# Layer normalisation on ScalarE, loads in order of need, and the query weight's low halves on VectorE

## The chip, the cores and the metric

One core of a Trainium2 chip runs the whole program in one launch. The metric is the device time of one execution in microseconds. Three timed runs of the kernel before gave 288.5, 288.61 and 289.27 us; the median is 288.61. The trace comes from one further execution, taken with the profiler on.

## The reference, cut to what matters

Eight samples of 128 tokens with 512 features (x) and a context of the same shape go through four steps, each of them a residual on a layer normalisation without weights:

```python
x = x + tanh(g_xattn[0]) * xattn0(ctx, ctx, layernorm(x))   # one head: softmax(LN(x) ctx^T / sqrt(128)) ctx
x = x + tanh(g_ffn[0])   * ffn0(layernorm(x), ...)          # x W0 + bias + LoRA of the sample + shared LoRA
x = x + tanh(g_xattn[1]) * xattn1(layernorm(x), ctx, ctx)   # 32 heads of 16, 8 key heads, rotary, Wq Wk Wv Wo
x = x + tanh(g_ffn[1])   * ffn1(layernorm(x), ...)          # x Wb + bias + 8 gated experts of rank 16
# layernorm(x) = (x - mean) / sqrt(var + 1e-5)
```

All inputs and the output are float32.

## The kernel before, in words

Each sample is one tile of 128 tokens on the partitions by 512 features, and all eight stay in the SBUF tile X. For the four large weights a product in float32 is made of three products of rounded parts: a value is split into a high half (a rounding copy on ScalarE) and a low half (value less high half), and high x high, low x high and high x low are added in PSUM (`split_products`, whose matmul is L251). Hence every weight and every transposed activation has a `..._hi` step on ScalarE and a `..._lo` step on VectorE or GpSimd. The other products are plain float32.

Five programs, one for each engine, run beside each other. Each is a list of calls in an order written out by hand, and waits on semaphores inside the calls. An engine works its list strictly in order: a call that waits holds back all calls behind it. The lists mix the samples and the four steps, so that TensorE works on one sample while the others are being normalised, copied and split.

A normalisation of layer 0 to 3 of sample s goes: `ln_moments` on VectorE (L1356, L1359: mean and variance), `ln_scale` on GpSimd (L817, L819: variance + eps, then to the power -0.5), `ln_normalize` on GpSimd (L827: (X - mean) x rstd for all 512 columns into one of two XN buffers, in the order of XN_ORDER), four transposes on TensorE (`normalized`, L243), and a copy on ScalarE (`xt0_copy` L1015 for layer 0, `transposed_hi` L964 for the others) with the low half on VectorE (`transposed_lo`, L1295) into one of three HT buffers, in the order of HT_ORDER.

Loads. SyncE issues x and the context of samples 0 to 3, the positions, the first FFN weight (w0) and the two bias rows; ScalarE issues the shared LoRA factors, the constants, LoRA A, the key and value weights and LoRA B, and only then begins to compute. The first FFN weight lands in the slots X[4:8]. The query weight (wq) takes the same slots once w0 has been split (`w0_lo`), and x of samples 4 to 7 takes them after `wq_lo`. The low halves of the query weight are made by `split_wq` on GpSimd, from L783. The LoRA B rows of the samples go through DRAM: `b_out` stores them, `lora_b_in` loads them for one sample each. SyncE's list then holds, in order: wq, b_out(0), lora_b_in(0), lora_b_in(1), b_out(1), output weight, expert weights, base weight (which waits for all stores of b_out), and then context and x of samples 4 to 7.

TensorE's list begins with the shared LoRA product (L260), normalises and scores samples 0 to 3, forms the LoRA factors (L268, L278), and only then computes keys and values of samples 0 to 2 (L309) and the first FFN product (`ffn0`). The tanh gate of the first attention is multiplied into the probabilities on VectorE (L1401), and `residual0` (L1370) is a plain addition.

Of the kernel before, what the change touches and what calls it, by code (L numbers as in the profile page):

```python
# [24 lines left out]
B = 8  # L25
# [19 lines left out]
HT_ORDER = (("XT1", 0), ("XT1", 1), ("XT1", 2), ("XT1", 3), ("XT2", 0), ("XT2", 1), ("XT1", 4), ("XT2", 2),  # L45
            ("XT1", 5), ("XT2", 3), ("XT1", 6), ("XT1", 7), ("XT2", 4), ("XT2", 5), ("XT2", 6), ("XT2", 7),
            ("CNT", 0), ("CNT", 1), ("CNT", 2), ("XT3", 0), ("CNT", 3), ("XT3", 1), ("CNT", 4), ("XT3", 2),
            ("CNT", 5), ("XT3", 3), ("CNT", 6), ("XT3", 4), ("CNT", 7), ("XT3", 5), ("XT3", 6), ("XT3", 7))

XN_ORDER = ((0, 0), (0, 1), (0, 2), (0, 3), (1, 0), (1, 1), (1, 2), (1, 3), (2, 0), (2, 1), (0, 4), (0, 5), (0, 6),  # L50
            (0, 7), (1, 4), (2, 2), (2, 3), (1, 5), (1, 6), (1, 7), (2, 4), (2, 5), (2, 6), (2, 7), (3, 0), (3, 1),
# [4 lines left out]
def build(nc, x, cc, pos, consts, gbias_rows, lora_a, lora_b, as_rows, bs_rows, w0, wq, wo, wb, w_kv, w_ag, w_mb, out):  # L56
    with ExitStack() as stack:
# [6 lines left out]
        def sems(name, n):  # L64
# [53 lines left out]
        rstd = sb("rstd", [B, 1])  # L118
        smx = sb("smx", [B, 4])
# [21 lines left out]
        b_stored = sem("b_stored")  # L141
# [8 lines left out]
        ln_stats, ln_var, ln_eps, ln_rstd, xn_ready, resid = (  # L150
            sems(n, 4) for n in ("ln_stats", "ln_var", "ln_eps", "ln_rstd", "xn_ready", "resid"))
# [66 lines left out]
        def _(pe):  # L218
# [236 lines left out]
            shared_into_w0((0, 1, 2, 3))  # L455
            normalized(0, 0, 4)
            scores0(0, 5)
            normalized(0, 1, 6)
            scores0(1, 7)
            normalized(0, 2, 4)  # L460
            context0(0, 0)
            scores0(2, 1)
            normalized(0, 3, 2)
            context0(1, 3)
            scores0(3, 6)
            lora_b_of_samples(0, 5)
            context0(2, 4)
            normalized(1, 0, 7)
            lora_b_of_samples(1, 0)
            context0(3, 2)  # L470
            normalized(1, 1, 1)
            lora_a_of_samples(0, 3)
            lora_a_of_samples(1, 6)
            lora_a_of_samples(2, 4)
            lora_a_of_samples(3, 2)
            keys_values(0, 7)
            keys_values(1, 1)
            keys_values(2, 3)
            lora_down(0, 5)
            ffn0(0, 0)  # L480
            lora_down(1, 6)
            ffn0(1, 4)
            lora_up(0)
            normalized(1, 2, 2)
            normalized(1, 3, 7)
            lora_up(1)
            keys_on_rows(0, 5)
            keys_on_rows(1, 1)
            keys_values(3, 3)
            lora_down(2, 6)  # L490
            ffn0(2, 0)
            normalized(2, 0, 4)
            lora_down(3, 2)
            ffn0(3, 7)
            normalized(0, 4, 5)
            queries(0, 6)
            scores0(4, 1)
            lora_up(2)
            normalized(2, 1, 2)
            lora_up(3)  # L500
            context0(4, 3)
            queries_to_rows(0, 4)
            normalized(0, 5, 5)
            queries(1, 6)
            scores0(5, 1)
            normalized(0, 6, 0)
            scores_for_max(0, 0, (7, 2, 3, 5))
            scores0(6, 4)
            normalized(0, 7, 0)
            context0(5, 1)  # L510
            normalized(1, 4, 6)
            scores0(7, 7)
            normalized(2, 2, 0)
            scores_for_max(0, 1, (2, 3, 5, 6))
# [772 lines left out]
        def _(dve):  # L1287
# [513 lines left out]
```

## Time and profile before

| | |
|---|---|
| median of three runs | 288.61 us |
| profiled execution | 287.27 us, of which the span from first to last instruction is 285.5 us |
| TensorE busy | 257.4 us, 90% |
| VectorE busy | 181.8 us, 64% |
| GpSimd busy | 145.9 us, 51% |
| ScalarE busy | 106.8 us, 37% |
| TensorE clock granted, mean | 0.974 |
| moved by DMA | 19.66 MB |

The page of the profile gives for each engine its busy time, and in 40 equal slices of 7.1 us how busy it was, the clock that TensorE was granted and what the DMA engines moved. In the tables PE is TensorE's matmuls and PEld its weight loads, DVE is VectorE, ACT ScalarE, POOL GpSimd, SP SyncE; a q behind the name means the engine's queue of instructions such as DMA issues. Matmuls are pipelined and their ends modelled.

### The profile page before, as it was taken

How to read it: one execution, taken by the hardware profiler on the slowest of the kernel's cores; microseconds unless marked ns; L12 is line 12 of the kernel's file. 1: busy time of each engine (PE TensorE's matmuls, PEld its weight loads, DVE VectorE, ACT ScalarE, POOL GpSimd, SP SyncE). 2: the span in 40 equal slices, each digit the busy share in tenths (PEclk: the TensorE clock that was granted, in tenths of full speed). 3: DMA queues.
4: the chain of work that ended last, by engine and by line, in shares of the span. 5: the costliest groups of instructions: out<-in, count | busy, mean ns of one | idle time of the engine just before them, and what ended most of it. 6: DMA issues, size and time to landing. Idle time of an engine off the chain costs nothing.

```text
span 285.5 us, 5193 instructions
## 1 busy us (share of the span) xinstructions
PE 257.4 (90%) x1872; PEld 188.0 (66%) x1872; DVE 181.8 (64%) x456; ACT 106.8 (37%) x239; POOL 145.9 (51%) x162
## 2 busy tenths in 40 slices
PE   2429999995997979999998999999999999999995
PEld 0416487584775658766666767676766867788883
DVE  1167696335388866786868783678775855557562
ACT  2041551151252211237464436344365168221420
POOL 3727899667699998937220206143091050405600
PEclk9999999888699979999999999999999999999999
DMA  7994002897110000000000000000000101000011
GB/s 269 419 398 151 2 1 94 293 354 292 39 57 0 0 28 3 28 2 0 2 0 2 2 1 2 1 2 2 0 1 2 39 0 41 0 37 2 37 73 73
DMA packets 7080, 19.66 MB, mean 69 GB/s; under 512 B 912, under 2 KB 1168, under 8 KB 6288
## 3 DMA queue, kind: packets, MB, share of 16 engines
q1 hardware_dynamic: 6192, 16.28, 15.4%
q10 hardware_dynamic: 864, 3.06, 2.7%
q8 instruction: 15, 0.25, 0.3%
q14 instruction: 9, 0.07, 0.1%
HBM read 16.19 MB, written 3.15 MB: 68 GB/s over the span
## 4 chain that ended last, share of the span: by engine, by line
PE 65%; POOL 11%; DMA 11%; DVE 6%; SPq 3%; issue 2%; POOLq 0%
PE bank L251 30%; PE bank L243 11%; DMA X<-in_x 8%; POOL XN L827 7%; PE bank L407 6%; PE bank L392 5%; PE bank L372 4%; PE bank L309 3%; DMA b_dram<-PT 3%; PE bank L301 2%; POOL wb_s L783 1%; POOL rstd L819 1%; SPq L723 1%; PE bank L395 1%; PE bank L294 1%
## 5 line engine op out<-in xcount | busy, mean ns | idle before, releaser
L827 POOL TENSOR_SCALAR XN<-X,mv,rstd 128x512 f32<-128x512 f32 x32 | 66.5, 2080 | 4.7 <-PE bank L243 2.2
L817 POOL TENSOR_TENSOR ve<-mv,const 128x1 f32<-128x1 f32 x32 | 6.9, 214 | 78.4 <-DVE mv L1359 74.3
L1075 ACT ACTIVATE PT<-bank 128x512 f32<-128x512 f32 x64 | 33.1, 604 | 30.9 <-PE bank L395 30.9
L1447 DVE TENSOR_REDUCE NM<-bank 128x4 f32<-128x512 f32 x64 | 39.6, 681 | 7.7 <-PE bank L372 7.6
L964 ACT ACTIVATE HT<-bank 128x512 fp32r<-128x512 f32 x32 | 18.9, 599 | 45.5 <-PE bank L243 45.5
L243 PE MATMUL bank<-const,XN 128*128 128x128 f32 x128 | 21.9, 300 | 10.3 <-POOL XN L827 10.3
L1356 DVE BATCH_NORM_STATS2 stats<-X 128x6 f32<-128x512 f32 x32 | 22.0, 687 | 13.7 <-DMA X<-in_x 13.4
L243 PEld LDWEIGHTS bank<-const,XN 128*128 128x128 f32 x128 | 16.3, 153 | 18.1 <-POOL XN L827 9.6
L251 PE MATMUL bank<-wq_s,HT 128*128 128x512 f32 x96 | 27.9, 446 | 0.0
L1295 DVE TENSOR_TENSOR HT<-bank,HT 128x512 fp32r<-128x512 f32 x32 | 21.5, 683 | 9.0 <-ACT HT L964 8.9
L251 PE MATMUL bank<-w_s,HT 128*128 128x512 f32 x96 | 24.1, 399 | 0.0
L251 PE MATMUL bank<-wo_s,HT 128*128 128x512 f32 x96 | 24.0, 400 | 0.0
L251 PE MATMUL bank<-wb_s,HT 128*128 128x512 f32 x96 | 24.0, 398 | 0.0
L251 PEld LDWEIGHTS bank<-wq_s,HT 128*128 128x128 f32 x96 | 20.0, 216 | 4.4
L251 PEld LDWEIGHTS bank<-wb_s,HT 128*128 128x128 f32 x96 | 17.9, 188 | 4.8 <-issue 0.4
L834 POOL TENSOR_TENSOR X<-X,gbias 128x512 f32<-128x512 f32 x16 | 20.4, 1283 | 0.7
L251 PEld LDWEIGHTS bank<-wo_s,HT 128*128 128x128 f32 x96 | 17.6, 188 | 4.2
L251 PEld LDWEIGHTS bank<-w_s,HT 128*128 128x128 f32 x96 | 17.4, 188 | 3.6
L819 POOL TENSOR_TENSOR rstd<-ve,const 128x1 f32<-128x1 f32 x32 | 17.9, 560 | 2.5
L294 PE MATMUL bank<-CC,xt 128*128 128x128 f32 x64 | 11.5, 337 | 6.4 <-ACT xt L1015 6.4
L372 PEld LDWEIGHTS bank<-KBD,QN 32*128 32x128 f32 x384 | 12.5, 184 | 7.1 <-issue 7.0
L309 PE MATMUL bank<-wkv,CC 128*128 128x256 f32 x64 | 16.3, 403 | 0.9 <-DVE a_hl L1295 0.9
(134 smaller groups left out, 444.5 us busy)
## 6 DMA issues: line engine op xcount, KB each, us to landing
CC<-in_cc SPq DMA_DIRECT2D x8, 512.0 KB, 9.7
X<-in_x SPq DMA_DIRECT2D x8, 256.0 KB, 9.5
out<-X SPq DMA_DIRECT2D x8, 256.0 KB, 2.0
b_st<-b_dram SPq DMA_DIRECT2D x24, 64.0 KB
PT<-in_lora_a ACTq DMA_DIRECT2D x1, 1024.0 KB, 8.4
X<-in_w SPq DMA_DIRECT2D x1, 1024.0 KB, 13.2
PT<-in_lora_b ACTq DMA_DIRECT2D x1, 1024.0 KB, 14.5
X<-in_wq SPq DMA_DIRECT2D x1, 1024.0 KB, 4.8
```

Source lines behind the costliest of these rows:

```text
L243: last = pe.transpose(bank[0:m, col:col + k], piece, ident[0:k, 0:k])
L251: mm = pe.matmul(bank_ap, x_hl(i, c), w_hl(j, c), start=(first and n == 0), stop=(last and n == 3 * chunks - 1))
L309: mm = pe.matmul(bank[:, 0:2 * P], CC[:, s % NCC, D + c * P:D + (c + 1) * P], wkv[:, c], start=(c == 0), stop=(c == KC - 1))
L372: mm = pe.matmul(bank[:, r * 2 * P:(r + 1) * 2 * P], QN[rows, s % 2, i, q], KBD[rows, s % 2, j].rearrange("p m k -> p (m k)"), start=(r == ...
L819: pool.tensor_tensor(rstd[:, s], ve[:, s], half_neg, ALU.pow).then_inc(ln_rstd[layer], 1)
L827: pool.tensor_scalar(XN[:, n % NXN], X[:, s], mv[:, s, 0:1], rstd[:, s], ALU.subtract, ALU.mult).then_inc(xn_ready[layer], 1)
L834: pool.tensor_tensor(X[:, s], X[:, s], gbias[:, i], ALU.add).then_inc(xb_ready[i], 1)
L964: return act.activation(out_ap, in_ap, ACT.Copy)
L1075: act.activation(PT[:, 2 * t + m], at("S2", s, m, t)[:], ACT.Exp).then_inc(exp1_done, 1)
L1295: return dve.tensor_tensor(lo_ap, whole, hi_ap.bitcast(F32), ALU.subtract)
L1356: dve.bn_stats(stats[:, s], X[:, s]).then_inc(ln_stats[layer], 1)
L1447: dve.tensor_reduce(NM[:, 2 * rh:2 * rh + 2, 2 * t:2 * t + 2], at("S1", s, rh, t)[:].rearrange("p (r m k) -> p r m k", r=2, m=2), AX.X, AL ...
```

## The change

Normalisation: `ln_normalize` moves from GpSimd's list to ScalarE's, as one activation with a scale (rstd) and a bias read per partition; `ln_scale` on GpSimd gets a third small instruction that forms the bias, -mean x rstd. `split_wq` moves from GpSimd to VectorE. The gate of the first attention moves from the probabilities into `residual0`. Nearly all early loads go to SyncE in a new order, and ScalarE issues only the positions; `b_stored` becomes one semaphore for each half. All five lists, HT_ORDER, XN_ORDER and the PSUM banks are written out anew; TensorE begins with keys and values of sample 0, makes the shared LoRA product fifth and starts the query product of sample 0 ahead of the last first-step FFN product. Of the lists only the starts that the prediction walks through are shown.

```diff
 # SyncE: the load list
             x_slot_in(0)
-            sp.dma_start(pos_i[:], pos).then_inc(pos_in, 16)
+            sp.dma_start(const[:], consts).then_inc(const_in, 16)
             context_in(0)
+            sp.dma_start(wkv[:], w_kv).then_inc(kv_in, 16)
             x_slot_in(1)
             context_in(1)
             sp.dma_start(w0_raw, w0).then_inc(w0_in, 16)
+            sp.dma_start(as_t, as_rows).then_inc(shared_in, 16)
+            sp.dma_start(bs_t, bs_rows).then_inc(shared_in, 16)
+            context_in(2)
             x_slot_in(2)
-            context_in(2)
+            sp.dma_start(la, lora_a).then_inc(la_in, 16)
+            sp.dma_start(lb, lora_b).then_inc(lb_in, 16)
             x_slot_in(3)
             context_in(3)
...
             wq_in_after_w0()
             b_out(0)
             lora_b_in(0)
-            lora_b_in(1)
             b_out(1)
             wo_in_after_lora_b()
+            context_in(4)
+            lora_b_in(1)
+            context_in(5)
+            wb_in_after_lora_a()
             sp.dma_start(ag_raw, w_ag).then_inc(ag_in, 16)
+            x_slot_in(4)
             sp.dma_start(mb_raw, w_mb).then_inc(mb_in, 16)
-            wb_in_after_lora_a()
-            context_in(4)
-            x_slot_in(4)
-            context_in(5)
             x_slot_in(5)
...
 # GpSimd, ln_scale
                 pool.tensor_tensor(rstd[:, s], ve[:, s], half_neg, ALU.pow).then_inc(ln_rstd[layer], 1)
-
-            def ln_normalize(layer, s):
-                n = XN_ORDER.index((layer, s))
                 pool.wait_ge(ln_rstd[layer], s + 1)
-                if n >= NXN:
-                    before, t = XN_ORDER[n - NXN]
-                    pool.wait_ge(xt_f[before], t + 1)
-                pool.tensor_scalar(XN[:, n % NXN], X[:, s], mv[:, s, 0:1], rstd[:, s], ALU.subtract, ALU.mult
-                                   ).then_inc(xn_ready[layer], 1)
+                pool.tensor_scalar(ln_bias[:, s], mv[:, s, 0:1], rstd[:, s], -1.0, ALU.mult, ALU.mult
+                                   ).then_inc(ln_shift[layer], 1)
 # ScalarE
+            def ln_normalize(layer, s):
+                n = XN_ORDER.index((layer, s))
+                act.wait_ge(ln_shift[layer], s + 1)
+                if n >= NXN:
+                    before, t = XN_ORDER[n - NXN]
+                    act.wait_ge(xt_f[before], t + 1)
+                act.activation(XN[:, n % NXN], X[:, s], ACT.Identity, bias=ln_bias[:, s], scale=rstd[:, s]
+                               ).then_inc(xn_ready[layer], 1)
-            act.dma_start(as_t, as_rows).then_inc(shared_in, 16)
-            act.dma_start(bs_t, bs_rows).then_inc(shared_in, 16)
-            act.dma_start(const[:], consts).then_inc(const_in, 16)
-            act.dma_start(la, lora_a).then_inc(la_in, 16)
-            act.dma_start(wkv[:], w_kv).then_inc(kv_in, 16)
-            act.dma_start(lb, lora_b).then_inc(lb_in, 16)
+            act.dma_start(pos_i[:], pos).then_inc(pos_in, 16)
 # VectorE
+            def split_wq(h):
+                dve.wait_ge(wq_hi, h + 1)
+                minus_hi(wq_s[:, 1, 2 * h:2 * h + 2], wq_raw[:, 2 * h:2 * h + 2], wq_s[:, 0, 2 * h:2 * h + 2]
+                         ).then_inc(wq_lo, 1)
             def residual0(s):
...
-                dve.tensor_tensor(X[:, s], at("CTX0", s)[:], X[:, s], ALU.add).then_inc(resid[0], 1)
+                if s == 0:
+                    dve.wait_ge(gates_done, 1)
+                dve.scalar_tensor_tensor(out=X[:, s], in0=at("CTX0", s)[:], scalar=tg[:, 0:1], in1=X[:, s], op0=ALU.mult,
+                                         op1=ALU.add).then_inc(resid[0], 1)
...
-                dve.tensor_scalar(PR[:, s % 2], PR[:, s % 2], smx[:, s, 2:3], tg[:, 0:1], ALU.mult, ALU.mult
-                                  ).then_inc(p0_ready, 1)
+                dve.tensor_scalar(PR[:, s % 2], PR[:, s % 2], smx[:, s, 2:3], None, ALU.mult).then_inc(p0_ready, 1)
 # TensorE: the new list up to the first query product
+            keys_values(0, 0); normalized(0, 0, 1); keys_values(1, 2); scores0(0, 3)
+            shared_into_w0((4, 5, 6, 7)); normalized(0, 1, 1); keys_on_rows(0, 3); keys_values(2, 0); scores0(1, 4)
+            lora_a_of_samples(0, 1); context0(0, 5); lora_a_of_samples(1, 6)
+            lora_b_of_samples(0, 7); lora_b_of_samples(1, 3); normalized(0, 2, 1); context0(1, 5); normalized(1, 0, 4)
+            scores0(2, 6); normalized(0, 3, 1); keys_values(3, 5); scores0(3, 2); normalized(1, 1, 1)
+            lora_a_of_samples(2, 4); lora_a_of_samples(3, 6); keys_on_rows(1, 1); context0(2, 7); context0(3, 3)
+            normalized(1, 2, 2); lora_down(0, 7); lora_down(1, 1); ffn0(0, 3); lora_up(0); lora_down(2, 4)
+            normalized(1, 3, 6); ffn0(1, 2); lora_up(1); lora_down(3, 0); normalized(2, 0, 7); ffn0(2, 1); queries(0, 3)
 # VectorE: the new list between its third maximum and the last low half of LoRA A
+            max0(2); split_w0(0); split_w0(1); transposed_lo("XT1", 1); probabilities0(2); max0(3)
+            lora_b_lo(0); lora_b_lo(1); probabilities0(3); residual0(2); ln_moments(1, 2); keys_lo(1); residual0(3)
+            ln_moments(1, 3); lora_a_lo(2); lora_a_lo(3); k_products(2); transposed_lo("XT1", 2); split_wq(0)
```

## Rows read from the trace of the kernel before

**Rows 1.** The page: busy time by engine; what the DMA engines moved, in 40 slices.
```profile
PE 257.4 (90%) x1872; PEld 188.0 (66%) x1872; DVE 181.8 (64%) x456; ACT 106.8 (37%) x239; POOL 145.9 (51%) x162
...
GB/s 269 419 398 151 2 1 94 293 354 292 39 57 0 0 28 3 28 2 0 2 0 2 2 1 2 1 2 2 0 1 2 39 0 41 0 37 2 37 73 73
```

**Rows 2.** Busy time by stage: from:to, length, engines (instructions), granted clock, DMA share, GB/s.
```profile
0.00:28.00 28.00, 13.17 (x48) 9.16 (x49) 11.58 (x29) 6.18 (x12) 14.42 (x21) 1.00 0.81 315
28.00:60.00 32.00, 30.48 (x169) 21.90 (x168) 20.02 (x52) 10.87 (x26) 26.42 (x28) 0.95 0.34 114
60.00:76.00 16.00, 13.05 (x60) 10.42 (x58) 6.25 (x22) 6.11 (x11) 12.07 (x18) 0.79 0.65 251
76.00:112.00 36.00, 32.00 (x203) 23.59 (x202) 27.27 (x64) 10.20 (x23) 33.67 (x31) 0.95 0.06 17
112.00:260.00 148.00, 147.08 (x1284) 105.12 (x1283) 103.12 (x249) 68.12 (x149) 51.16 (x59) 1.00 0.02 8
260.00:286.00 26.00, 21.60 (x120) 17.83 (x118) 13.51 (x43) 5.28 (x19) 8.18 (x8) 0.97 0.14 50
```

**Rows 3.** TensorE's waits: total us, times, longest us.
```profile
PE bank L243 <- POOL XN L827: 10.3, 7, 3.5
PE bank L294 <- ACT xt L1015: 6.4, 2, 5.7
```

**Rows 4.** The chain that ended last, early stages: start us, us, what.
```profile
4.54 15.18 DMA X<-in_x
...
56.86 8.97 DMA X<-in_x
...
67.79 2.09 POOL XN L827
```

**Rows 5.** Timeline of TensorE: start us, us, instructions, idle time before.
```profile
20.47 2.04 PE L294 MATMUL bank<-CC,xt 128*128 128x128 f32 x8 [5.66 <-ACT xt L1015]
...
43.28 1.97 PE L309 MATMUL bank<-wkv,CC 128*128 128x256 f32 x8 [0.88 <-DVE a_hl L1295]
...
70.69 5.46 PE L251 MATMUL bank<-wq_s,HT 128*128 128x512 f32 x12
...
81.60 3.04 PE L251 MATMUL bank<-wq_s,HT 128*128 128x512 f32 x12
...
91.65 1.06 PE L294 MATMUL bank<-CC,xt 128*128 128x128 f32 x8
```

**Rows 6.** DMA issues: count, KB each, median us from issue to landing.
```profile
X<-in_w SPq DMA_DIRECT2D x1, 1024.0 KB, 13.2
```

**Rows 7.** Groups by line, whole span: count, busy us, mean ns, idle before.
```profile
L827 POOL TENSOR_SCALAR XN<-X,mv,rstd 128x512 f32<-128x512 f32 x32 | 66.5, 2080 | 4.7 <-PE bank L243 2.2
...
L1295 DVE TENSOR_TENSOR HT<-bank,HT 128x512 fp32r<-128x512 f32 x32 | 21.5, 683 | 9.0 <-ACT HT L964 8.9
...
L819 POOL TENSOR_TENSOR rstd<-ve,const 128x1 f32<-128x1 f32 x32 | 17.9, 560 | 2.5
...
L817 POOL TENSOR_TENSOR ve<-mv,const 128x1 f32<-128x1 f32 x32 | 6.9, 214 | 78.4 <-DVE mv L1359 74.3 <-DMA const<-in_consts 4.0
...
L783 POOL TENSOR_TENSOR wq_s<-X,wq_s 128x1024 fp32r<-128x1024 f32 x2 | 4.8, 2400 | 0.0
...
L1295 DVE TENSOR_TENSOR w_s<-X,w_s 128x1024 fp32r<-128x1024 f32 x2 | 2.8, 1444 | 0.0
...
L964 ACT ACTIVATE w_s<-X 128x1024 fp32r<-128x1024 f32 x2 | 2.1, 1056 | 6.0 <-DVE X L1327 5.8
...
L999 ACT ACTIVATE mb_s<-cn 128x512 fp32r<-128x512 f32 x1 | 0.6, 624 | 0.0
```

**Rows 8.** Timeline of VectorE at 37.6 us.
```profile
37.60 1.77 DVE L1305 CAST pos_f<-pos_i 128x8 f32<-128x8 int32 x1
```

**Rows 9.** What GpSimd and ScalarE waited for: total us, times, longest us.
```profile
POOL ve L817 <- DVE mv L1359: 74.3, 13, 15.3
...
ACT HT L964 <- PE bank L243: 45.5, 20, 7.7
```

More of the change, by code:

```diff
@@ new lines, in _ @@
+            values_to_tokens(1, 0, 4)
+            keys_values(5, 2)
+            scores_for_max(3, 1, (7, 5, 6, 3))
+            attention_out(0, 0)
+            scores_less_max(2, 1, (4, 1, 2, 7))
+            keys_on_rows(4, 5)
+            queries_to_rows(4, 6)
+            queries(5, 3)
+            scores_for_max(4, 0, (0, 5, 4, 6))
+            normalized(2, 7, 1)
+            max_on_rows(3, 2)
+            values(2, 0, 7)
+            scores_less_max(3, 0, (3, 0, 2, 5))
+            values_to_tokens(1, 1, 7)
@@ new lines, in _ @@
+            values(2, 1, 4)
+            scores_for_max(4, 1, (6, 3, 1, 0))
+            keys_values(6, 7)
+            scores_less_max(3, 1, (2, 5, 4, 6))
+            keys_on_rows(5, 3)
+            queries_to_rows(5, 1)
+            queries(6, 0)
+            outputs_on_rows(1, 3)
+            scores_for_max(5, 0, (2, 1, 5, 4))
+            values_to_tokens(2, 0, 6)
+            max_on_rows(4, 7)
+            values_to_tokens(2, 1, 0)
+            attention_out(1, 3)
+            scores_for_max(5, 1, (7, 6, 2, 1))
@@ new lines, in _ @@
+            values_to_tokens(4, 1, 5)
+            values(5, 1, 1)
+            scores_for_max(7, 0, (7, 3, 6, 0))
+            outputs_on_rows(4, 5)
+            values_to_tokens(5, 0, 2)
+            experts_on_rows(0, 4)
+            values_to_tokens(5, 1, 1)
+            values(6, 0, 7)
+            base(0, 3)
+            scores_for_max(7, 1, (6, 0, 7, 2))
+            outputs_on_rows(5, 4)
+            values_to_tokens(6, 0, 5)
+            attention_out(4, 1)
+            scores_less_max(6, 1, (6, 0, 7, 2))
@@ new lines, in _ @@
+            max_on_rows(7, 5)
+            normalized(3, 1, 4)
+            experts_up(0)
+            normalized(3, 2, 6)
+            attention_out(5, 1)
+            scores_less_max(7, 0, (0, 7, 2, 3))
+            values(6, 1, 4)
+            scores_less_max(7, 1, (5, 6, 1, 0))
+            experts_down(1, 7)
+            experts_down(2, 2)
+            values(7, 0, 3)
+            values_to_tokens(6, 1, 4)
+            values(7, 1, 5)
+            outputs_on_rows(6, 6)
+            values_to_tokens(7, 0, 1)
@@ new lines, in _ @@
+            values_to_tokens(7, 1, 0)
+            base(1, 7)
+            experts_on_rows(1, 2)
+            normalized(3, 3, 3)
+            base(2, 4)
+            outputs_on_rows(7, 5)
+            experts_on_rows(2, 1)
+            attention_out(6, 2)
+            experts_up(1)
+            experts_up(2)
+            experts_down(3, 6)
+            normalized(3, 4, 3)
+            attention_out(7, 0)
+            experts_down(4, 1)
+            experts_on_rows(3, 5)
+            base(3, 2)
@@ new lines, in _ @@
+            ln_normalize(3, 2)
+            values_out(5, 0)
+            exponentials(6, 0)
+            values_out(5, 1)
+            transposed_hi("CNT", 4)
+            experts_hi(0)
+            values_out(6, 0)
+            transposed_hi("CNT", 5)
+            exponentials(6, 1)
+            transposed_hi("XT3", 1)
+            transposed_hi("XT3", 2)
+            max_rows(7)
+            ln_normalize(3, 3)
+            ln_normalize(3, 4)
+            exponentials(7, 0)
+            values_out(6, 1)
@@ L1693, in _ @@
[L1693 to L1703 removed]
+            maxima(7, 0)
+            attention_rows(5, 0)
+            experts_lo(0)
+            transposed_lo("CNT", 4)
+            attention_rows(5, 1)
+            maxima(7, 1)
```

885 lines of the change are left out of this document (397 added, 488 removed).

## The prediction

> **What bounds the kernel now.** I read the stage table first, then what TensorE waited for, then the chain of waits in the early stages, then the groups by line, and last single rows of the timeline. The page gives TensorE 257.4 us of a 285.5 us span, so 28.1 us are idle [rows 1]. The stage table shows where: from 112 to 260 us it idles 0.9 us of 148, but from 0 to 28 it idles 14.8, from 28 to 60 1.5, from 60 to 76 3.0, from 76 to 112 4.0; of the last 26 us some 3.2 are the last residual and store and 0.7 a gap [rows 2]. So the long middle is TensorE's own work, and only the first 112 us can give anything.
>
> What ends the early waits: 10.3 us wait for the normalised rows that GpSimd writes, 6.4 for the scaled transpose that ScalarE copies behind them [rows 3]. The chain says what stands behind that: X was waited for until 19.7 us, X again from 56.9 to 65.8, then GpSimd's 2.09 us normalisation [rows 4]. The second is an order, not bandwidth: the GB/s row falls from 398 and more to 151, 2, 1 and 94 in the slices from 21 to 50 us and comes back to 293 after that [rows 1], because SyncE's program holds samples 4 to 7 behind the stored LoRA factors.
>
> A second loss hides inside the busy time. Eight score products took 2.04 us at 20 us and 1.06 at 92; twelve query products 5.46 at 71 us, after a 3 us gap, and 3.04 at 82 [rows 5]. The slow ones run at about half pace. From 60 to 76 the granted clock reads 0.79, part of it at the lower of the two levels (1.2 for 2.4 GHz); from 0 to 28 it reads 1.00 all the same [rows 2], so there I go by durations. I put the excess at 6.4 us before 28 (13.2 us busy, nearly all at half pace), 1.5 at 56 to 60, 3.0 at 71 to 76 and 1.8 at 103 to 108: 12.7. Work at full pace is then 257.4 - 12.7 = 244.7 us, and nothing in the diff changes that.
>
> **The change part by part.** *Loads.* All early loads stand in SyncE's queue in the order of first use, in place of two queues sharing the engines; its issues run ahead of the transfers, so moving ScalarE's six there costs nothing, and ScalarE, which keeps only the positions, is free sooner. By the end of the first slice (7.1 us) 269 GB/s have moved 1.92 MB, and 0.40 MB per us follow [rows 1]. Keys and values of sample 0 need x, the constants, one context slot and the key weight, 1.42 MB: about 5.9 us, so the first product starts at 6.4 in place of 4.4 (+2.0). The first FFN weight landed 13.2 us after its issue at 3.0 [rows 6], at 16.3; now 3.24 MB stand up to its end: 7.1 + (3.24 - 1.92)/0.40 = 10.4. TensorE, which idled 14.8 us before 28, has three samples of keys and values (1.97 us each at full pace [rows 5]) and the LoRA factors to put there.
>
> Walking the programs from there with the durations of the rows, TensorE is dense from 6.4 to about 36, but for 0.5 us: key products, scores and shared factor to 17, keys on rows and sample 2 to 20, scores, LoRA A and B and contexts to 29, the fourth sample and the last LoRA A to 36. Its slow first part ends sooner: before, the first dense stretch ran from 20.4 to about 27 at half pace; I take as much from 6.4 on, excess 3.4 in place of 6.4.
>
> Then VectorE is late. Between 30 and 43 us it does in order two halves of the FFN weight (1.44 each), five low halves and residuals of 0.68 [rows 7], three smaller ones, two sets of moments, two maxima and two normalised probabilities: some 11 us, and for several it waits for a copy. Context 3 waits 1.4 us for it, the normalised rows of sample 2 some 2.5, the first LoRA product 0.6: 4.5 us idle, and I allow 1.6 of slow pace behind it (between the 1.5 and the 3.0 above). The first FFN product begins at 44, where before it began at 46, but some 4.4 us of other work is already done.
>
> Samples 4 to 7: the query weight is requested at 33, its low half is done at 47, and its slot can take x of sample 4. By then SyncE has queued 3.7 MB from 41 us on (output and base weights, two context slots, expert weights), 9 to 10 us: it lands near 52, before at 65.8 [rows 4], and TensorE wants it only at 62 to 65. So the 3.0 us gap and the 3.0 us of slow pace at 60 to 76 go.
>
> *Normalisation on ScalarE.* 32 instructions of 2080 ns leave GpSimd, 66.5 us [rows 7], and 32 small ones of about 0.2 come (the size of its one-column add, 214 ns). On ScalarE no row has this form, with a scale and a bias read per partition. It is bounded by the copy of 128x512 from SBUF, 0.62, and by the copy of twice that, 1.06 [rows 7]; I take 0.7, near the first. That is 32 x 0.7 = 22 us on an engine that is busy 107 of 285.5 us [rows 1], and the way from moments to normalised rows becomes 0.21 + 0.56 + 0.2 + 0.7 = 1.7 with 0.3 of hand-over, in place of 2.85 and 0.2: one us per normalisation that TensorE waits for. The 10.3 us of waits were seven, so this alone is some 7 of them, inside the stages above. At 1.06 it would be 0.36 more for each, 2.5 us over seven.
>
> The Trainium skill, "ScalarE: Activation LUTs", Rules for kernel authors, speaks against this part: multiplication and addition belong on VectorE. The same page, What ACT_TABLE_LOAD costs, prices an activation at 186 ns plus 0.833 per column plus 93 for each operand read per partition; an estimate from that is 0.80 us here, and the sum would come out 0.7 us later. No row here shows the two operands.
>
> *Query weight.* GpSimd loses two instructions of 2400 ns, VectorE gets two of 1444 or less (the same form on the FFN weight) [rows 7]. They can be held while GpSimd works: a cast of eight columns took 1774 ns at 37.6 us [rows 8] while GpSimd did the query weight, whose mean is 2400 a half. So 2.4 to 4.8 us on VectorE, and I take 2.9; they lie in the VectorE stretch after 43, beside two FFN products of 3 us, so 0 to 2 us reach TensorE; I take 0. Less GpSimd work also means fewer such holds.
>
> *From 76 to 112.* GpSimd was busy 33.7 of 36 us there, VectorE 27.3 [rows 2]; the normalisations were the bound. Now GpSimd loses some 12 of them (25 us) and VectorE, with 45 us of work by its program beside 49 of TensorE's, is next. Of 4.0 us idle and 1.8 slow I leave 2.5 and 0. Bounds: 0, and all the 5.8 again. *The gate* moved from the probabilities to the residual makes that 0.75 in place of 0.68, eight times, under other waits: nothing. *After 112* the plan is new but the work the same; I keep its 0.9 + 0.7 = 1.6 and the 3.2 at the end.
>
> **The sum.** 6.4 start + 244.7 work + 5.0 slow pace + 5.0 idle to 45 us + 2.5 + 1.6 + 3.2 = 268.4 us of span, 17.1 less than 285.5. The profiled execution took 287.27, so the changed one 270.2; the median of the three runs is 1.34 above that, hence 288.61 - 17.1 = 271.5.
>
> **Rivals.** *TensorE dense all the way.* The planned order hides VectorE's stretch, and the gaps of 4.5 + 1.6, and of 2.5, fall to 2: 271.5 - 6.6 = 265. For it: 112 to 260 shows that such an order can be dense. Against it: VectorE's in-order list before the first FFN product is longer than TensorE's.
>
> *VectorE takes GpSimd's place as bound.* It was busy 27.3 of 36 us from 76 to 112 while GpSimd set the pace; with TensorE's part compressed its share is 90%, and each operation waits in order for a copy of ScalarE, which now also normalises. The gap of 4.5 becomes 8, the 5.8 of 76 to 112 stay, and 2 us of gaps come after 112: 271.5 + 3.5 + 3.3 + 2 = 280.
>
> *ScalarE's order holds it back: slower.* GpSimd waited 74.3 us for VectorE's moments [rows 9], with little behind it. Now ScalarE waits at those places, and behind a waiting normalisation stand copies and exponentials that TensorE needs. This decides from 18 us on, 0.56 for each of 32; at 0.75 each it is 24 us, so 295. Against it: ScalarE itself waited 45.5 us for the transposes [rows 9] and has room.
>
> *The change doesn't do what it says:* the landing of x4 stays at 65 because the low halves of LoRA B (before it in SyncE's order) are late, and the 2 us later start eats the rest: 288, no change.
>
> **How the numbers follow.** Forecast 0.60 (its own range 267 to 277), dense 0.17, VectorE 0.16, no change 0.02, slower 0.05. Leaving out about 2 in 10 and taking in the bounds of the unknown prices (2.5 and 2 us up, 2.5 down, and half of the rivals beyond), the range is 262 to 281. Differences under 0.3%, 0.9 us, are about what a measurement cannot tell from no change. Faster 0.93, same 0.02, slower 0.05.
>
> **What would show it.** In the changed profile: first product near 6.4; the FFN weight's sums on VectorE before 18; the DMA row without a hole from 21 to 50; x of sample 4 landed by 55; query products of sample 0 by 58, not 71; TensorE's waits for normalised rows under 3 us; table loads on ScalarE that don't grow with the normalisations. Wrong if TensorE's idle time before 60 stays above 15 us, if idle after 112 grows by more than 5, or if ScalarE's normalisation takes over 1.1 us.

## The result, and the profile after

The changed kernel takes 269.52 us (median) where the kernel before, run beside it, takes 288.56: a ratio of 0.9347, 95% interval [0.9275, 0.9419], so 19 us less. The prediction was 271.5 us, with a range of 262 to 281. The profiled execution took 269.28 us, its span is 267.5. Timed once more among the experiments, the changed kernel gave 269.42 us and 0.9349 [0.9296, 0.9402]. Ratios leave out executions over 1.5% longer than the fastest of the same kernel; medians keep them.

The page of the changed kernel, its busy times and its row of what the DMA engines moved in 40 slices of 6.7 us, answers to [rows 1].

```profile
PE 248.5 (93%) x1872; PEld 183.4 (69%) x1872; DVE 181.0 (68%) x458; ACT 130.0 (49%) x271; POOL 86.8 (32%) x160
...
GB/s 244 412 413 98 48 189 286 278 386 107 58 13 0 32 20 10 2 0 2 4 0 2 0 2 1 2 0 2 0 4 0 42 0 4 0 78 34 47 0 119
```

The same 1872 matmuls take 248.5 us in place of 257.4: 8.9 us of the 18.0 that the span lost are pace, the same work in less busy time. The rest is idle time, 267.5 - 248.5 = 19.0 us in place of 28.1. The table by stage (columns as in [rows 2]) shows where.

```profile
0.00:28.00 28.00, 19.89 (x115) 14.81 (x116) 14.33 (x49) 14.45 (x27) 9.46 (x28) 1.00 0.71 279
28.00:60.00 32.00, 25.48 (x135) 19.41 (x135) 19.47 (x45) 15.69 (x30) 19.55 (x27) 0.89 0.71 246
60.00:76.00 16.00, 14.96 (x83) 11.35 (x82) 11.71 (x34) 9.85 (x18) 14.14 (x23) 1.00 0.23 77
76.00:112.00 36.00, 36.00 (x292) 26.47 (x290) 30.40 (x68) 13.96 (x28) 14.80 (x30) 1.00 0.04 12
112.00:245.00 133.00, 133.00 (x1153) 95.58 (x1152) 94.00 (x228) 71.00 (x151) 27.55 (x53) 1.00 0.02 7
245.00:268.00 23.00, 19.16 (x106) 15.77 (x104) 11.08 (x39) 5.09 (x19) 1.30 (x1) 1.00 0.15 57
...
28.00:45.00 17.00, 11.47 (x67) 9.11 (x67) 12.70 (x30) 9.42 (x20) 10.93 (x17) 0.85 0.48 165
```

From 76 us TensorE has no gap until the last residual and store; GpSimd, busy 33.7 of 36 us from 76 to 112 before, is busy 14.8. Before 28 us idle time fell from 14.8 to 8.1; from 28 to 60 it grew from 1.5 to 6.5, and 5.5 of that lie before 45. So up to 60 us it fell only from 16.3 to 14.6; the larger part, 6.0 us, was saved from 60 to 112 (3.0 and 4.0 before, 1.0 and none now). What TensorE waited for (us in total, times, longest) answers to [rows 3]: normalised rows 4.2 us in place of 10.3.

```profile
PE bank L310 <- DMA wkv<-in_w_kv: 7.7, 1, 7.7
PE bank L244 <- ACT XN L984: 4.2, 2, 3.0
PE bank L346 <- DMA b_st<-b_dram: 2.0, 3, 1.0
PE bank L302 <- DVE PT L1356: 1.3, 1, 1.3
```

The chain that ended last (start us, us, what; [rows 4]) begins with the key weight in place of x; its other long transfer is that of the stored LoRA rows.

```profile
2.09 5.56 DMA wkv<-in_w_kv
...
57.98 11.04 DMA b_st<-b_dram
```

Single rows of the timeline: the first product, still at half pace ([rows 5] has 1.97 us for the same form); GpSimd's bias step held beside VectorE; VectorE's wait for a copy behind that step; the residual and the normalisation of sample 2 and the longest wait for normalised rows behind them; the first two FFN products, with a GpSimd addition held between them; the query products; and x of sample 4, for which VectorE waits until 59.42.

```profile
7.69 3.78 PE L310 MATMUL bank<-wkv,CC 128*128 128x256 f32 x8 [7.69 <-DMA wkv<-in_w_kv]
...
28.65 2.35 DVE L1298 TENSOR_TENSOR w_s<-X,w_s 128x1024 fp32r<-128x1024 f32 x2
...
28.96 2.09 POOL L828 TENSOR_SCALAR ln_bias<-mv,rstd 128x1 f32<-128x1 f32 x1
...
33.27 0.69 DVE L1298 TENSOR_TENSOR HT<-bank,HT 128x512 fp32r<-128x512 f32 x1 [2.27 <-ACT HT L931]
...
37.04 0.75 DVE L1380 SCALAR_TENSOR_TENSOR X<-bank,tg,X 128x512 f32<-128x512 f32 x1 [0.29 <-PE bank L302]
...
40.03 0.81 ACT L984 ACTIVATE XN<-X,ln_bias,rstd 128x512 f32<-128x512 f32 x1 [1.73 <-POOL ln_bias L828]
...
40.90 1.11 PE L244 MATMUL bank<-const,XN 128*128 128x128 f32 x4 [2.98 <-ACT XN L984]
...
43.52 4.54 PE L252 MATMUL bank<-w_s,HT 128*128 128x512 f32 x12
...
44.65 2.53 POOL L835 TENSOR_TENSOR X<-X,gbias 128x512 f32<-128x512 f32 x1
...
49.97 3.05 PE L252 MATMUL bank<-w_s,HT 128*128 128x512 f32 x12
...
58.83 2.96 PE L252 MATMUL bank<-wq_s,HT 128*128 128x512 f32 x12
...
59.42 0.69 DVE L1364 BATCH_NORM_STATS2 stats<-X 128x6 f32<-128x512 f32 x1 [1.66 <-DMA X<-in_x]
```

The groups by line (busy us, mean ns) give the prices that [rows 7] could only bound.

```profile
L984 ACT ACTIVATE XN<-X,ln_bias,rstd 128x512 f32<-128x512 f32 x32 | 25.8, 816 | 8.9 <-POOL ln_bias L828 8.6 <-PE bank L244 0.2
...
L828 POOL TENSOR_SCALAR ln_bias<-mv,rstd 128x1 f32<-128x1 f32 x32 | 10.8, 337 | 3.2
...
L1298 DVE TENSOR_TENSOR wq_s<-X,wq_s 128x1024 fp32r<-128x1024 f32 x2 | 2.4, 1211 | 0.0
...
L1308 DVE CAST pos_f<-pos_i 128x8 f32<-128x8 int32 x1 | 0.2, 157 | 0.0
```

### The profile page after: what moved, and what is told of

It is laid out like the page before. It is cut to its first block, busy times and chain, and to the rows that moved or that the text cites. A ratio compares the mean times of both kernels' runs of the same rounds, so it can differ in the third digit from the quotient of the medians.

```text
span 267.5 us, 5224 instructions
## 1 busy us (share of the span) xinstructions
PE 248.5 (93%) x1872; PEld 183.4 (69%) x1872; DVE 181.0 (68%) x458; ACT 130.0 (49%) x271; POOL 86.8 (32%) x160
## 4 chain that ended last, share of the span: by engine, by line
PE 79%; SPq 7%; DMA 7%; ACT 2%; DVE 1%; issue 1%; POOL 1%; ACTq 0%; POOLq 0%
PE bank L252 35%; PE bank L244 13%; PE bank L408 6%; PE bank L373 5%; PE bank L393 5%; PE bank L310 5%; DMA b_st<-b_dram 4%; SPq L725 4%; DMA wkv<-in_w_kv 2%; PE bank L302 2%; PE bank L295 2%; PE bank L396 1%; PE bank L269 1%; SPq L694 1%; SPq L699 1%
## 5 line engine op out<-in xcount | busy, mean ns | idle before, releaser
L835 POOL TENSOR_TENSOR X<-X,gbias 128x512 f32<-128x512 f32 x16 | 21.7, 1360 | 28.7 <-ACT XN L984 28.6
L984 ACT ACTIVATE XN<-X,ln_bias,rstd 128x512 f32<-128x512 f32 x32 | 25.8, 816 | 8.9 <-POOL ln_bias L828 8.6
L252 PE MATMUL bank<-w_s,HT 128*128 128x512 f32 x96 | 25.9, 421 | 0.0
L310 PE MATMUL bank<-wkv,CC 128*128 128x256 f32 x64 | 17.6, 424 | 7.7 <-DMA wkv<-in_w_kv 7.7
L244 PE MATMUL bank<-const,XN 128*128 128x128 f32 x128 | 20.4, 287 | 4.2 <-ACT XN L984 4.2
L252 PE MATMUL bank<-wq_s,HT 128*128 128x512 f32 x96 | 24.3, 401 | 0.0
L252 PEld LDWEIGHTS bank<-w_s,HT 128*128 128x128 f32 x96 | 18.7, 201 | 4.2
L252 PEld LDWEIGHTS bank<-wq_s,HT 128*128 128x128 f32 x96 | 17.5, 188 | 3.7
L310 PEld LDWEIGHTS bank<-wkv,CC 128*128 128x128 f32 x64 | 13.0, 214 | 9.9 <-DMA wkv<-in_w_kv 7.7
L931 ACT ACTIVATE CU<-bank 128x512 f32<-128x512 f32 x16 | 9.7, 606 | 16.2 <-PE bank L408 16.2
## 6 DMA issues: line engine op xcount, KB each, us to landing
PT<-in_lora_b SPq DMA_DIRECT2D x1, 1024.0 KB, 12.9
```

Of the source, the lines that this page charges most:

```text
L244: last = pe.transpose(bank[0:m, col:col + k], piece, ident[0:k, 0:k])
L252: mm = pe.matmul(bank_ap, x_hl(i, c), w_hl(j, c), start=(first and n == 0), stop=(last and n == 3 * chunks - 1))
L310: mm = pe.matmul(bank[:, 0:2 * P], CC[:, s % NCC, D + c * P:D + (c + 1) * P], wkv[:, c], start=(c == 0), stop=(c == KC - 1))
L835: pool.tensor_tensor(X[:, s], X[:, s], gbias[:, i], ALU.add).then_inc(xb_ready[i], 1)
L931: return act.activation(out_ap, in_ap, ACT.Copy)
L984: act.activation(XN[:, n % NXN], X[:, s], ACT.Identity, bias=ln_bias[:, s], scale=rstd[:, s]).then_inc(xn_ready[layer], 1)
```

## The experiments

All ratios are to the kernel before, run on the same chip in the same rounds.

| kernel | median us | ratio | 95% interval |
|---|---|---|---|
| changed, timed again | 269.42 | 0.9349 | 0.9296 to 0.9402 |
| e1: before, new loads only | 290.45 | 1.0072 | 1.003 to 1.0115 |
| e8: before, normalisation on ScalarE only | 279.75 | 0.9765 | 0.971 to 0.982 |
| e3: changed, normalisation on GpSimd | 290.78 | 1.0106 | 1.0051 to 1.016 |
| e3b: the same, spread out | 287.33 | 0.9989 | 0.9945 to 1.0033 |
| e2a: changed, early loads as before | 276.27 | 0.9619 | 0.9567 to 0.9671 |
| e2b: changed, late loads as before | 268.90 | 0.9372 | 0.9299 to 0.9445 |
| e4: changed, query weight on GpSimd | 272.35 | 0.9439 | 0.9302 to 0.9575 |
| e5: changed, keys loaded first | 268.67 | 0.9333 | 0.9283 to 0.9383 |
| e6b: changed, hold avoided | 272.39 | 0.9428 | 0.9373 to 0.9483 |
| e7: e5, e6b and e2b together | 269.15 | 0.9327 | 0.9276 to 0.9377 |
| e9: e7, normalisation ahead of copies | 270.57 | 0.9373 | 0.9314 to 0.9432 |

**The loads alone.** The kernel before with the changed kernel's load list, early and late, and a semaphore for each half of the stored rows; what the other four engines compute, and in which order, is as before.

```diff
 # kernel before, SyncE
+            sp.dma_start(const[:], consts).then_inc(const_in, 16)
             context_in(0)
+            sp.dma_start(wkv[:], w_kv).then_inc(kv_in, 16)
...
             sp.dma_start(w0_raw, w0).then_inc(w0_in, 16)
+            sp.dma_start(as_t, as_rows).then_inc(shared_in, 16)
+            sp.dma_start(bs_t, bs_rows).then_inc(shared_in, 16)
```

> The kernel before with the new list of loads alone (one queue, order of need, both halves of the stored LoRA factors with their own semaphore); every other list as before. Theory A (loads and lists belong together): TensorE still begins with the shared LoRA product, which now waits until about 11 us; x of sample 4 lands at about 63 in place of 65.8; the time is 283 to 287 us, ratio 0.98 to 0.995. Theory B (the order of the loads alone gives the gain): 270 to 274 us, ratio about 0.945. Theory C (the lists alone): no change, ratio 0.997 to 1.003.

Measured: 1.0072, slightly slower, and outside what all three theories allowed. TensorE's waits in it:

```profile
PE bank L260 <- DMA CU<-in_bs_rows: 13.5, 1, 13.5
PE bank L345 <- DMA b_st<-b_dram: 6.2, 1, 6.2
```

Its program still begins with the shared LoRA product, whose factor now stands behind the first FFN weight. The late order costs it 6.2 us more: the stored LoRA rows of the second sample are now issued behind the output weight and a context slot. An order of need is worth nothing to a program that needs something else first.

**The normalisation alone.** The kernel before, with `ln_normalize` on ScalarE and the bias step on GpSimd; lists and loads otherwise as they were.

```diff
 # kernel before, GpSimd ln_scale
-                pool.tensor_scalar(XN[:, n % NXN], X[:, s], mv[:, s, 0:1], rstd[:, s], ALU.subtract, ALU.mult
-                                   ).then_inc(xn_ready[layer], 1)
+                pool.tensor_scalar(ln_bias[:, s], mv[:, s, 0:1], rstd[:, s], -1.0, ALU.mult, ALU.mult
+                                   ).then_inc(ln_shift[layer], 1)
...
 # kernel before, ScalarE
+                act.activation(XN[:, n % NXN], X[:, s], ACT.Identity, bias=ln_bias[:, s], scale=rstd[:, s]
+                               ).then_inc(xn_ready[layer], 1)
```

> The kernel before with the normalisation on ScalarE alone: the bias step on GpSimd, each normalisation in ScalarE's list in front of the first call that had started after it in the trace of before; loads, query weight and all other lists as before. Theory A (each normalisation that TensorE waits for gets one us shorter, whatever the lists): some 7 us less, 280 to 283 us, ratio 0.97 to 0.98. Theory B (old lists were written around a normalisation of 2 us on GpSimd, so the stretches wait for something else): 286 to 289 us, ratio 0.995 to 1.0. The prediction's slower rival (ScalarE's order holds copies back): 290 us and more.

Measured: 0.9765, so 6.8 us of 288 (5.2 to 8.4). What ScalarE and TensorE waited for in it:

```profile
ACT XN L981 <- POOL ln_bias L822: 25.6, 15, 4.9
...
PE bank L295 <- ACT xt L988: 9.0, 2, 5.2
PE bank L244 <- ACT XN L981: 6.5, 4, 3.0
PE bank L261 <- DMA CU<-in_bs_rows: 4.7, 1, 4.7
```

The move pays by itself, within the ratio of theory A, though ScalarE stands 25.6 us for the bias, three times what it does in the changed kernel (8.6).

**Everything but the normalisation.** The changed kernel with `ln_normalize` on GpSimd and no bias step: in e3 right behind each variance step, in e3b at the places in GpSimd's list where the trace of the changed kernel has them.

```diff
 # changed kernel, GpSimd
-                pool.tensor_scalar(ln_bias[:, s], mv[:, s, 0:1], rstd[:, s], -1.0, ALU.mult, ALU.mult
-                                   ).then_inc(ln_shift[layer], 1)
+                pool.tensor_scalar(XN[:, n % NXN], X[:, s], mv[:, s, 0:1], rstd[:, s], ALU.subtract, ALU.mult
+                                   ).then_inc(xn_ready[layer], 1)
```

> The changed kernel with the normalisation back on GpSimd, right behind each variance step and without the bias step; loads, lists and the query weight as changed. Prediction's theory: about one us for each normalisation that TensorE waits for, some 7 us: 274 to 279 us, ratio 0.95 to 0.965. Rival (loads give the gain, normalisation is hidden): 269 to 271 us. Rival (GpSimd, waiting in order for the buffers, holds its other steps back): 282 us and more, ratio above 0.975.

> As e3, but each normalisation stands in GpSimd's list where ScalarE began it in the trace of the changed kernel, so that GpSimd waits less for the two buffers. Theory A (2.1 us and GpSimd's own time are the cost): 284 to 289 us, TensorE's waits for normalised rows stay above 10 us. Theory B (e3's loss is the waiting in order, 33.7 us of GpSimd waiting for transposes): 274 to 279 us.

Measured: 1.0106 and 0.9989. GpSimd's order makes some 3 us between the two; the whole gain is gone in both, more than the prediction's theory in e3 allowed (0.95 to 0.965). TensorE's wait in e3b, and its stage from 76 to 112 us:

```profile
PE bank L244 <- POOL XN L834: 20.3, 13, 3.3
```

```profile
76.00:112.00 36.00, 28.63 (x185) 20.94 (x186) 23.93 (x60) 7.21 (x19) 30.48 (x32) 0.95 0.05 18
```

TensorE idles 7.4 of these 36 us beside a GpSimd that is busy 30.5; in the changed kernel it idles none. Before it idled 4.0 there [rows 2]: new lists on top of the old normalisation gain before 76 us (197.7 us of TensorE's busy time are left then, 200.7 before) and lose it behind (12.9 us idle from there, 8.8 before).

**The early loads, then the late ones.** In e2a the constants, weights and LoRA factors are issued by ScalarE again, in the order of before; in e2b context and x of samples 4 to 7 and the base weight follow the output weight as before.

```diff
 # e2a, ScalarE (and the same six lines out of SyncE's list)
-            act.dma_start(pos_i[:], pos).then_inc(pos_in, 16)
+            act.dma_start(as_t, as_rows).then_inc(shared_in, 16)
+            act.dma_start(bs_t, bs_rows).then_inc(shared_in, 16)
...
 # e2b, SyncE
+            lora_b_in(1)
             b_out(1)
             wo_in_after_lora_b()
-            context_in(4)
-            lora_b_in(1)
-            context_in(5)
-            wb_in_after_lora_a()
```

> The changed kernel with the loads ahead of the query weight as they were before, on two queues; all else as changed. Theory A: the key and value weight lands near 14 us in place of 7.6, the first product starts 6.5 later, and 5 to 7 us of that reach the end: 274 to 277 us, ratio about 0.955. Theory C (the lists alone give the gain and hide a late start): 269 to 271 us, ratio 0.935.

> The changed kernel with the loads behind the query weight in the order of before (LoRA B rows 0 and 1, both stores, output, expert and base weights, then context and x of samples 4 to 7). The prediction's theory: x of sample 4 lands after all weights, TensorE has a gap of some 3 us at its normalisation and runs slow behind it: 273 to 276 us, ratio 0.95 to 0.955. Rival: the bytes ahead of x of sample 4 are about the same in both orders (3.4 and 3.7 MB), it lands within 2 us of the changed kernel's 59.4, and the time is 268.5 to 271 us, ratio 0.935.

Measured: 0.9619 against 0.9349, so the early order is worth 0.027, 7.8 us. TensorE's first wait in e2a:

```profile
PE bank L310 <- DMA wkv<-in_w_kv: 14.2, 1, 14.2
```

TensorE starts 6.5 us later (14.2 for 7.7), and the span is 6.2 longer. The late order is worth nothing that can be told: 0.9372. SyncE's issues of the first LoRA rows' store and of that x, in the kernel before, and then in e2b:

```profile
43.76 0.81 SPq L715 DMA_DIRECT2D b_dram<-PT  x2
...
56.86 0.43 SPq L698 DMA_DIRECT2D X<-in_x  x1
```

```profile
36.82 0.81 SPq L717 DMA_DIRECT2D b_dram<-PT  x2
...
49.80 0.42 SPq L699 DMA_DIRECT2D X<-in_x  x1
```

With the old late order x is issued 7.1 us earlier than before, since the store ahead of it is issued 6.9 us earlier: the new programs form the low halves of LoRA B sooner. That moved x; the new order behind it adds 2.6 us (issued at 47.17 in the changed kernel), and by e2b's time nothing needed them.

**The query weight.** `split_wq` goes back to GpSimd.

```diff
 # changed kernel, GpSimd
             ln_scale(1, 3)
+            split_wq(0)
+            split_wq(1)
             add_bias(0, 2)
...
 # VectorE
-            split_wq(0)
-            split_wq(1)
```

> The changed kernel with the two low halves of the query weight back on GpSimd, behind the variance step of layer 1, sample 3; all else as changed. Prediction: 2.4 to 4.8 us on VectorE hidden beside the first FFN products, so no change either way: 268 to 271 us, span within 1 us of 267.5. Rival (GpSimd's in-order list delays the bias additions and keys behind 4.8 us): 271 to 274 us. Rival (VectorE was the bound there): 265 to 267 us.

Measured: 0.9439 [0.9302, 0.9575], which spans the changed kernel's 0.9349. Whether this part is worth nothing or some us stays open. The move of the gate was not run by itself.

**An earlier start.** The key weight and the first context slot are loaded ahead of x and the constants.

```diff
+            sp.dma_start(wkv[:], w_kv).then_inc(kv_in, 16)
+            context_in(0)
             x_slot_in(0)
             sp.dma_start(const[:], consts).then_inc(const_in, 16)
-            context_in(0)
-            sp.dma_start(wkv[:], w_kv).then_inc(kv_in, 16)
```

> The changed kernel with the key and value weight and the first context slot in front of x and the constants in the list of loads. Theory A (e2a: a late start reaches the end nearly in full): the first product starts at 5.8 to 6.3 in place of 7.7, the first normalisation still ends before the keys and values of sample 0, span 1.2 to 1.8 us shorter. Theory B (VectorE's stretch at 30 to 42 us absorbs an earlier start): span within 0.5 us of the changed kernel's.

Measured: 0.9333 against 0.9349, no difference that can be told. First product, the stage from 28 to 45, and two contexts in it that took 2.02 us in the changed kernel:

```profile
5.73 3.75 PE L310 MATMUL bank<-wkv,CC 128*128 128x256 f32 x8 [5.73 <-DMA CC<-in_cc]
```

```profile
28.00:45.00 17.00, 12.24 (x63) 9.00 (x62) 12.16 (x28) 8.37 (x17) 10.84 (x15) 0.70 0.58 200
```

```profile
34.32 3.12 PE L302 MATMUL bank<-CC,PR 128*128 128x512 f32 x4 [1.34 <-DVE PT L1356]
```

TensorE starts 1.96 us earlier. By 28 us it is seven matmuls ahead (122 for 115), but from 28 to 45 it does 63 in place of 67 and is busy 0.8 us longer with them, at a granted clock of 0.70 in place of 0.85. Its first FFN product starts 1.25 us earlier (42.27 for 43.52), its first query product 0.98 (57.85 for 58.83): half of the lead is gone by then, part of it at the slow pace and 0.5 in a longer wait for stored LoRA rows. The other half is less than two executions of the changed kernel differ by (spans of 267.5 and 266.1).

**The hold.** In the changed kernel the bias step at 28.96 us, one column, took 2.09 us beside VectorE's two FFN weight halves, and TensorE waited 1.22 us behind it. Here VectorE does `probabilities0(2)`, which reads one tile and a scalar per row, ahead of them.

```diff
 # changed kernel, VectorE
             max0(2)
+            probabilities0(2)
             split_w0(0)
             split_w0(1)
             transposed_lo("XT1", 1)
-            probabilities0(2)
             max0(3)
```

> The changed kernel with the third probabilities in front of the two low halves of the first FFN weight in VectorE's list. Theory A (GpSimd's one-column bias step took 2.09 us at 29 us because VectorE was splitting that weight, both inputs in SBUF): the step takes under 0.4 us, TensorE's 1.2 us wait for the normalised rows at 31 us goes, span 0.8 to 1.5 us shorter. Theory B (the 2.09 us have another cause): the step stays at some 2 us and the span within 0.5.

Measured: 0.9428, some 2 us above the changed kernel, with intervals that just overlap. Rows of its timeline; e7, which has the same order, shows the same times for the first four (0.27, 2.51, 1.08, 3.57):

```profile
29.38 0.27 POOL L828 TENSOR_SCALAR ln_bias<-mv,rstd 128x1 f32<-128x1 f32 x1
...
29.61 2.50 POOL L835 TENSOR_TENSOR X<-X,gbias 128x512 f32<-128x512 f32 x2
...
29.88 1.08 DVE L1410 TENSOR_SCALAR PR<-PR,smx 128x128 f32<-128x128 f32 x1
...
30.88 3.57 DVE L1298 TENSOR_TENSOR w_s<-X,w_s 128x1024 fp32r<-128x1024 f32 x2
...
40.32 2.00 ACT L931 ACTIVATE wq_s<-X 128x1024 fp32r<-128x1024 f32 x2 [4.04 <-DMA X<-in_wq]
...
42.23 0.80 ACT L984 ACTIVATE XN<-X,ln_bias,rstd 128x512 f32<-128x512 f32 x1
```

The weight halves beside it were the cause of the 2.09 us: without them the step takes 0.27. But now GpSimd's bias addition, free sooner, holds VectorE, whose two halves take 3.57 us in place of 2.35. They end at 34.4 in place of 31.0, the query weight's load (which needs their slot) starts as much later, ScalarE waits 4.04 us for it, and the normalisation behind that in ScalarE's list is done at 43.0 in place of 40.8; its bias was ready at 41.05, so 1.2 us of that stand behind the copies.

**All three together,** e5, e6b and the late order of e2b:

> The changed kernel with e5's loads, e6b's order and the late loads in the order of before (e2b, whose wait for the stored LoRA rows was 0.2 in place of 2.0 us). If the three add up: 1.5 + 1.2 + 1 us, span 263.5 to 265, ratio to before about 0.92. If TensorE finds the next wait each time: span 266 to 267.5.

Measured: 0.9327, the same as the changed kernel. TensorE's longest wait after its start is now 4.9 us, for the normalised rows that stand behind ScalarE's copies of the query weight; those copies had waited 4.17 us for its load.

**The normalisation ahead of those copies,** in e7:

```diff
 # ScalarE
+            ln_normalize(1, 2)
             wq_hi_part(0)
+            transposed_hi("XT1", 2)
             wq_hi_part(1)
-            ln_normalize(1, 2)
-            transposed_hi("XT1", 2)
             ln_normalize(1, 3)
```

> The combined kernel again (keys first, probabilities of sample 2 ahead of the first FFN weight's low halves, stored LoRA rows where they were), with one change in ScalarE's list: the normalisation of layer 1, sample 2 stands ahead of the two rounding copies of the query weight, and the transpose's copy of that sample between the two. In the combined kernel the bias of that normalisation was ready at 38.2 us, but ScalarE took it up at 40.2, behind the 2.0 us of copies that had waited 4.2 us for the query weight to land, and TensorE waited 4.9 us. Theory A (ScalarE's in-order list made that wait): the normalised rows begin at 38.3, TensorE's wait is 2.9 to 3.1 us, the first FFN product begins at 41.5 in place of 43.7, and the span is 1.5 to 2.5 us shorter, 264.5 to 265.5, ratio to the kernel before 0.924 to 0.929. Theory B (what is gained there is paid back by slow pace or by a wait for the stored LoRA rows behind it, as it was when the keys came first): the wait shrinks to 3 us all the same, but the FFN product runs at half pace or the wait for the stored rows grows from 1.4 to 3 us, and the ratio stays at 0.930 to 0.934.

Measured: 0.9373. The wait is 2.20 us and the first FFN product starts at 40.86, 2.8 us earlier than in e7 and at full pace: the list made that wait. The time did not follow. Rows of its timeline:

```profile
39.41 0.66 PE L244 MATMUL bank<-const,XN 128*128 128x128 f32 x4 [2.20 <-ACT XN L984]
...
40.86 3.01 PE L252 MATMUL bank<-w_s,HT 128*128 128x512 f32 x12
...
51.72 2.00 ACT L931 ACTIVATE wo_s<-PT 128x1024 fp32r<-128x1024 f32 x2 [3.99 <-DMA PT<-in_wo]
...
53.62 0.80 ACT L984 ACTIVATE XN<-X,ln_bias,rstd 128x512 f32<-128x512 f32 x1
...
54.48 0.93 PE L244 MATMUL bank<-const,XN 128*128 128x128 f32 x4 [2.89 <-ACT XN L984]
...
55.06 4.44 PE L252 MATMUL bank<-w_s,HT 128*128 128x512 f32 x12
```

The same pattern stands 14 us later: ScalarE waits 3.99 us for the output weight, a normalisation stands behind those copies too, TensorE waits 2.89, and its next product runs at 4.44 us in place of 3.05. From 45 to 60 us the DMA engines are busy all the time in this kernel (share 1.00), so the output weight, issued at 44.34, could not come sooner in this order. With the changed kernel's late order it is issued at 41.59; that the two go together was not tried. No variant beats the changed kernel by more than the intervals tell.

## Why the prediction was right

**The sum, term by term.** Start 7.69 (6.4 predicted); busy 248.5 (244.7 + 5.0 = 249.7); idle from there to 45 us 0.4 + 5.5 = 5.9 (5.0); 45 to 76 us 1.0 + 1.0 = 2.0 (0); 76 to 112 none (2.5); the rest 3.3 (4.8). Signed: +1.3, -1.2, +0.9, +2.0, -2.5, -1.5, together -1.0: 267.5 for 268.4 with the rounding. The forecast had 4.2 us too little idle time before 76 us and 5.2 too much elsewhere, pace included. Each error is small; that they nearly cancel is luck. The other 1.1 us between 271.5 and 269.52 are the step from the profiled execution to the median, 1.34 us before and 0.24 now.

**The signs it named.** Met: query products of sample 0 by 58 (58.83), three table loads on ScalarE as before, a normalisation under 1.1 us, no more idle time after 112. Missed: the first product (7.69 for 6.4), the row of what the DMA engines moved (98 and 48 GB/s in the slices from 20 to 33 us, so the hole is shorter but there), x of sample 4 by 55 (59.4), waits for normalised rows under 3 us (4.2 in all, though the longest is 2.98). The FFN weight's sums on VectorE ran from 16.4 to 18.9 where 18 was the limit. "Wrong if idle time before 60 stays above 15 us" was close: 14.6, and 15.4 in the second profiled execution of the changed kernel. So its account of the first 60 us held only narrowly.

**Start.** The step counted 1.42 MB up to the end of the key weight, as if the transfers went strictly one after the other. The bytes came nearly as fast as it said (238 GB/s to 6.4 us, 1.52 MB), but the key weight landed only at 7.69, when 2.04 MB had moved: some 0.6 MB of other transfers had gone beside it (x of sample 1, listed behind it, landed at 8.3). By e5 these 1.3 us cost nothing that can be told.

**TensorE's early work.** Right: dense from 7.7 to 28 but for 0.4 us, first FFN product at 43.5 (44 predicted). e2a shows that the early order carries this (7.8 us), e1 that it does so only with the new lists.

**VectorE late before 43.** Right in place and size, but only in part in its reason. A context waits 1.34 us for VectorE (1.4 predicted), and TensorE waits 2.98 for sample 2's normalised rows (2.5). VectorE is late less by its own work than by waiting: it stood 2.27 us until 33.27 for a copy behind the held bias step. And the residual of sample 2, at 37.04, had waited only 0.29 us, for the context itself; the 2.98 us are the chain from there over moments, bias and normalisation to 40.84, with too little other work in TensorE's list. The 0.6 for LoRA did not show; 1.22 us came from the hold, which the prediction looked for on VectorE's side alone.

**The late loads.** Wrong. The prediction had x of sample 4 land near 52, and gave the end of the gap and slow pace at 60 to 76 (6 us) to the order behind the LoRA rows. It was issued at 47.17, behind LoRA rows and the base weight, and landed 12.2 us later at 59.4, where the prediction counted 9 to 10 us from 41; TensorE transposed it at 64.9. e2b removes that order and keeps the time. By the traces the gap closed because LoRA B was split 7 us sooner; no run moved that alone. What the new order did bring is the wait for the stored LoRA rows, 2.0 us here and 0.2 in e2b.

**The normalisation.** The size was right: "some 7 us" alone, 6.8 by e8. Its place in the whole was not seen: with new lists and loads, which were written for the fast normalisation, it decides over all 18 us (0.9989 in e3b, with two orders of GpSimd's list tried). Step by step from the kernel before: normalisation 6.8 (e8), then lists, late loads, query weight and gate 0.0146 or 4.2 (e8 to e2a), then early loads 7.8; in another order the same parts would be credited otherwise. One activation took 0.816 us, not 0.7: the plain copy of the same shape was the wrong row to lean on, and the range of 0.62 to 1.06 held. The estimate of 0.80 from the formula of the Trainium skill, "ScalarE: Activation LUTs", What ACT_TABLE_LOAD costs, agrees with 0.816. The Trainium skill, "ScalarE: Activation LUTs", Rules for kernel authors, sends multiplication and addition to VectorE. That was not tried; from 76 to 112 us VectorE is busy 30.4 of 36 us without them, ScalarE 14.0 with them.

**The query weight.** Predicted at nothing on TensorE's path; 1.21 us a half, and by e4 not shown otherwise.

**76 us and after.** The 2.5 us left there were too careful, and with them the rival in which VectorE takes GpSimd's place: it is busy 30.4 of 36 us, and TensorE idles none of them.

**The slower rival,** ScalarE's order holding it back, did not decide, for ScalarE waits only 8.6 us for the bias in all. But it is real in miniature: e6b, e7 and e9 each show a normalisation behind copies that wait for a transfer, in front of waits of 2.9 to 4.9 us of TensorE.

## What to carry to other kernels

Parts of such a change are not worth a fixed amount each: the faster normalisation gave 7 us alone and 18 together with an order written for it, and that order and the loads without it gave nothing. Ask of every reordering which engine must keep up with the closer spacing. In an in-order program put work that has its inputs ahead of copies that wait for a transfer, and follow what then comes next: three local gains here (2 us of start, 1.2 of a hold, 3 of an order) were all met by waits or slow pace behind them.

## What the runs showed of the hardware

GpSimd and VectorE hold each other, in both directions, and a step of one column as well as one of 512. A one-column step on GpSimd (median 0.27 us) took 2.09, to the end of two VectorE halves, so the hold can last over two instructions in a row. In the other direction VectorE's normalised probabilities took 1.08 in e6b in place of 0.29, beside GpSimd's addition, and the cast of [rows 8] 1.77 in place of the 0.157 it takes now. At 44.65 us in the changed kernel a GpSimd addition took 2.53 in place of 1.28, beside a half of the query weight, which itself took 1.20. The Trainium skill, "SBUF — State Buffer", SBUF: two separate sides, says that the two share a pair of ports, that a GpSimd operation or a VectorE one of certain kinds (in a mode with two ports, or with two SBUF inputs against a GpSimd one that reads SBUF), whichever starts first, gets it for its whole instruction, and that the other waits. These rows agree in that the other waits (they don't show the mode of the cast and of the probabilities), and the hold across two instructions goes beyond it.

TensorE's slow pace follows its idle time: after 7.69 us of nothing the first product took 3.78 us in place of 1.97 (the row by stage reads 1.00 there all the same), after the gaps at 36 to 41 the first FFN product 4.54 in place of 3.05 (granted clock from 28 to 45: 0.85, part of it at 1.2 of the two levels 1.2 and 2.4 GHz), and in e9 the product behind the 2.89 us gap 4.44. In the last two a gap of 2.9 to 3.0 us was followed by a loss of another 1.4 to 1.5 in the product behind it. That is no fixed price: in the kernel before, a gap of 2.95 was followed by a query product of 5.46 in place of 3.04 [rows 5], and in e9 a gap of 2.20 by a product at full pace, while the two contexts ahead of that gap had taken 3.37 in place of 2.02.
